# Macaron block: attention operands in two 16-bit parts on two row halves, with the weighted sum between the two max units of a key chunk

### What does this kernel compute?

```python
def attn(x):
    Q = (x @ Wq.T + bq).reshape(b, t, HQ, HD).transpose(0, 2, 1, 3)
    K = (x @ Wk.T + bk).reshape(b, t, HKV, HD).transpose(0, 2, 1, 3)
    V = (x @ Wv.T + bv).reshape(b, t, HKV, HD).transpose(0, 2, 1, 3)
    Q, K = _rope(Q, K)
    K, V = jnp.repeat(K, G, axis=1), jnp.repeat(V, G, axis=1)
    scores = jnp.einsum('bhqd,bhkd->bhqk', Q, K) / np.sqrt(HD)
    w = jax.nn.softmax(scores, axis=-1)
    return jnp.einsum('bhqk,bhkd->bhqd', w, V).transpose(0, 2, 1, 3).reshape(b, t, D) @ Wo.T + bo

x = x + 0.5 * ffn(layernorm(x))
x = x + attn(layernorm(x))
x = x + 0.5 * ffn(layernorm(x))
```

### What does the change do?

Queries and keys are split into two f16 parts (high, low) in place of three bf16 parts, and a score takes three products of parts, so 48 rows (50 with the two of the maximum) in place of 96 (98). The operands of even heads lie in partitions 0 to 63 and those of odd heads in partitions 64 to 127; keys are loaded into both halves. The order of heads and max units is such that a score matmul on one half is followed by a max matmul on the other. In a key chunk the order is now score, max, score, max, weighted sum, score, max, score, max. The negated maximum is scaled by 2^-14 and meets a row of 2^14. `Balance`, in the first tile of the first feed-forward, measures the projection weights and scales queries and keys against each other by a power of two. The projections lose the middle part: a cast on ScalarE and a subtraction on GpSimd.

```diff
+class Balance:
...
+        self.parts = [(w_qkv[:, :, 0:FQ], bias[:, 0:FQ]), (w_qkv[:, :, FQ:FA], bias[:, FQ:FA])]
...
+    def measure_queries(self, dve):
+        dve.wait_ge(self.w_in, W_DMAS * 16)
+        w, b = self.parts[0]
+        dve.tensor_reduce(self.largest[:, 0:1], w, AX.XY, ALU.max, apply_absolute_value=True).then_inc(self.measured, 1)
+
+    def measure_rest(self, dve):
+        w, b = self.parts[1]
+        dve.tensor_reduce(self.largest[:, 1:2], w, AX.XY, ALU.max, apply_absolute_value=True).then_inc(self.measured, 1)
+        for k in range(2):
+            dve.tensor_reduce(self.largest[:, 2 + k:3 + k], self.parts[k][1], AX.X, ALU.max,
+                              apply_absolute_value=True).then_inc(self.measured, 1)
+
+    def total_over_rows(self, pe, ps):
+        pe.wait_ge(self.measured, 4)
+        pe.matmul(ps[:, 0:4], self.ones, self.largest[:], start=True, stop=True).then_inc(self.summed, 1)
+
+    def take_factors(self, dve, ps):
+        dve.wait_ge(self.summed, 1)
+        dve.tensor_copy(self.total[:], ps[:, 0:4]).then_inc(self.copied, 1)
+        dve.wait_ge(self.copied, 1)
+        dve.tensor_tensor(self.size[:], self.total[:, 0:2], self.total[:, 2:4], ALU.add).then_inc(self.sized, 1)
+        dve.wait_ge(self.sized, 1)
+        dve.tensor_scalar(self.exponent[:], self.size[:].bitcast(mybir.dt.int32), 23, None,
+                          ALU.logical_shift_right).then_inc(self.exponents, 1)
+        dve.wait_ge(self.exponents, 1)
+        dve.tensor_tensor(self.half[:], self.exponent[:, 1:2], self.exponent[:, 0:1],
+                          ALU.subtract).then_inc(self.differed, 1)
+        dve.wait_ge(self.differed, 1)
+        dve.tensor_scalar(self.exponent[:, 0:1], self.half[:], 1, None, ALU.arith_shift_right).then_inc(self.halved, 1)
+        dve.wait_ge(self.halved, 1)
+        for k, sign in enumerate((1.0, -1.0)):
+            dve.tensor_scalar(self.biased[:, k:k + 1], self.exponent[:, 0:1], sign, 127.0, ALU.mult,
+                              ALU.add).then_inc(self.signs, 1)
+        dve.wait_ge(self.signs, 2)
+        dve.tensor_scalar(self.factor[:], self.biased[:], 23, None, ALU.logical_shift_left).then_inc(self.factors, 1)
+
+    def apply(self, dve, k):
+        dve.wait_ge(self.factors, 1)
+        for part in self.parts[k]:
+            dve.tensor_scalar(part, part, self.factor[:, k:k + 1].bitcast(F32), None, ALU.mult)
+
+
+def ffn(nc, name, rows, x_in, stored, src, before, dst, wt, ident, ones, neg_half, start_next, balance=None):
...
+                    if balance and isinstance(t, int) and t == 0:
+                        if c == 1:
+                            balance.measure_queries(dve)
+                        if c == 2:
+                            balance.measure_rest(dve)
+                        if c == 6:
+                            balance.take_factors(dve, out_ps[2])
+                        if c == 9:
+                            balance.apply(dve, 0)
+                        if c == 10:
+                            balance.apply(dve, 1)
...
+                    if balance and isinstance(t, int) and t == 0 and c == 4:
+                        balance.total_over_rows(pe, out_ps[2])
...
-        high = sb("high", [P, 2, NF, 2 * P], BF16)
-        rest = sb("rest", [P, 2, NF, P], F32)
-        mid = sb("mid", [P, 2, NF, 2 * P], BF16)
-        low = sb("low", [P, 2, NF, 2 * P], BF16)
+        high = sb("high", [P, 2, NF, 2 * P], F16)
+        low = sb("low", [P, 2, NF, 2 * P], F16)
...
-            def remainder(i, k):
+            def low_part(i, k):
                 dve.wait_ge(highs, i + 1)
-                after(dve, lows, i - 1)
-                nc.vector.tensor_tensor(rest[:, k % 2], feat_ps[:, 0:NF, :],
-                                        high[:, k // 2 % 2, :, (k % 2) * P:(k % 2 + 1) * P],
-                                        ALU.subtract).then_inc(rests, 1)
+                cols = slice((k % 2) * P, (k % 2 + 1) * P)
+                nc.vector.tensor_tensor(low[:, k // 2 % 2, :, cols], feat_ps[:, 0:NF, :],
+                                        high[:, k // 2 % 2, :, cols], ALU.subtract).then_inc(lows, 1)
...
-            def low_part(i, k):
-                pool.wait_ge(mids, i + 1)
-                cols = slice((k % 2) * P, (k % 2 + 1) * P)
-                nc.gpsimd.tensor_tensor(low[:, k // 2 % 2, :, cols], rest[:, k % 2], mid[:, k // 2 % 2, :, cols],
-                                        ALU.subtract).then_inc(lows, 1)
-
-            steps(pool, NSUB, [(0, root), (3, sine), (5, low_part)], unroll=RX, peel=RX)
+            steps(pool, NSUB, [(0, root), (3, sine)], unroll=RX, peel=RX)
...
-            def mid_part(i, k):
-                act.wait_ge(rests, i + 1)
-                nc.scalar.copy(mid[:, k // 2 % 2, :, (k % 2) * P:(k % 2 + 1) * P], rest[:, k % 2]).then_inc(mids, 1)
-
-            steps(act, NSUB, [(2, copy_turned), (5, high_part), (5, mid_part)], unroll=RX, peel=RX)
+            steps(act, NSUB, [(2, copy_turned), (5, high_part)], unroll=RX, peel=RX)
...
-                after(pe, rests, i)
+                after(pe, lows, i)
...
-TERMS = ((0, 0), (0, 1), (1, 0), (1, 1), (0, 2), (2, 0))
+TERMS = ((0, 0), (1, 0), (0, 1))
 SROWS = len(TERMS) * HD
 KROWS = SROWS + 2
+SLOT = P // 2
+SLOTS = P // SLOT
+ANCHOR = 2.0 ** 14
 QB = 512
 NB = T // QB
...
+ORDER = (0, 2, 1, 3)
+UNITS = [(2 * (u // 8) + 1 - u % 2, u // 2 % 4) for u in range(MU)]
+Q_DMAS = K_DMAS = len(TERMS) * SLOTS
...
-        self.q = [sb(f"q{k}", [KROWS, GH, T], BF16) for k in range(2)]
-        self.km = [sb(f"km{k}", [SROWS, T], BF16) for k in range(2)]
-        self.ks = [sb(f"ks{k}", [KROWS, T], BF16) for k in range(2)]
+        self.q = [sb(f"q{k}", [P, GH // SLOTS, T], F16) for k in range(2)]
+        self.km = [sb(f"km{k}", [P, T], F16) for k in range(2)]
+        self.ks = [sb(f"ks{k}", [P, T], F16) for k in range(2)]
...
             src = self.qk_parts[b][bass.ds(g * (GH * HD), GH * HD), part, h * QB:(h + 1) * QB]
-            sp.dma_start(self.q[k][s * HD:(s + 1) * HD, :, h * QB:(h + 1) * QB],
-                         src.rearrange("(j d) t -> d j t", d=HD)).then_inc(self.q_in[k][h], 16)
+            for slot in range(SLOTS):
+                r0 = slot * SLOT + s * HD
+                sp.dma_start(self.q[k][r0:r0 + HD, :, h * QB:(h + 1) * QB],
+                             src.rearrange("(i o d) t -> o d i t", o=SLOTS, d=HD)[slot]).then_inc(self.q_in[k][h], 16)
 
     def load_k(self, sp, G, dst, done):
         b, g = G // HKV, G % HKV
         for s, (_, part) in enumerate(TERMS):
-            sp.dma_start(dst[s * HD:(s + 1) * HD, :],
-                         self.qk_parts[b][bass.ds(g * HD + FQ, HD), part, :]).then_inc(done, 16)
+            for slot in range(SLOTS):
+                r0 = slot * SLOT + s * HD
+                sp.dma_start(dst[r0:r0 + HD, :],
+                             self.qk_parts[b][bass.ds(g * HD + FQ, HD), part, :]).then_inc(done, 16)
...
+        anchor = sb("anchor", [2, T], F16)
...
-                        sp.dma_start(q[k][SROWS + r:SROWS + r + 1, j, h * QB:(h + 1) * QB],
+                        row = j % SLOTS * SLOT + SROWS + r
+                        sp.dma_start(q[k][row:row + 1, j // SLOTS, h * QB:(h + 1) * QB],
                                      max_parts[j * (MU // GH):(j + 1) * (MU // GH), h, r, :]).then_inc(max_in[k][h], 16)
...
+            sp.wait_ge(ones_set, 1)
+            for k in range(2):
+                for slot in range(SLOTS):
+                    row = slot * SLOT + SROWS
+                    sp.dma_start(ks[k][row:row + 2, :], anchor[:]).then_inc(anchor_in, 16)
             store_max(0, 0, 0)
...
-            def maxima(m, k, h, u):
-
-                j, c = u // (QB // P), u % (QB // P)
-                after(pe, maxed, m * MU + (u - 1))
-                for half in range(T // QB):
-                    last = nc.tensor.matmul(max_ps[u % 2][:, half * QB:(half + 1) * QB],
-                                            q[k][0:SROWS, j, h * QB + c * P:h * QB + (c + 1) * P],
-                                            km[k][:, half * QB:(half + 1) * QB], start=True, stop=True)
-                last.then_inc(m_done, 1)
+            def maxima(m, k, h, u, half):
+                j, c = UNITS[u]
+                rows = slice(j % SLOTS * SLOT, j % SLOTS * SLOT + SROWS)
+                if half == 0:
+                    after(pe, maxed, m * MU + (u - 1))
+                done = nc.tensor.matmul(max_ps[u % 2][:, half * QB:(half + 1) * QB],
+                                        q[k][rows, j // SLOTS, h * QB + c * P:h * QB + (c + 1) * P],
+                                        km[k][rows, half * QB:(half + 1) * QB], start=True, stop=True)
+                if half == T // QB - 1:
+                    done.then_inc(m_done, 1)
 
             def turn_maxima(m, h, ps):
                 pe.wait_ge(maxed, m * MU + MU)
```

(127 more changed lines are left out.)

### What does the profiler show before the change?

One profiled execution on the slowest core, in us unless ns is written; L12 is line 12 of the kernel. 1 busy time (PEld: TensorE's weight loads), 2 busy tenths in 40 slices (PEclk: granted clock), 3 DMA queues, 4 the chain that ended last, 5 costly groups with the idle time before them and its releaser, 6 DMA issues. The chain is left out here.

```text
span 3517.8 us, 53208 instructions
## 1 busy us (share of the span) xinstructions
PE 3248.7 (92%) x16160; PEld 1283.3 (36%) x16160; DVE 2155.8 (61%) x2674; ACT 1710.1 (49%) x3188; POOL 933.6 (27%) x788
## 2 busy tenths in 40 slices
PE   1189999999888899999999999999998899999999
PEld 0144444444454122222222222222223344444444
DVE  9934333332577888888888888888872344333332
ACT  4434333332122377777777777777772033333332
POOL 6826444444455000000000000000002245444443
PEclk9999999999999799999999999999999999999999
DMA  3300111101334111111111111111124601100001
GB/s 96 101 34 11 39 37 41 44 33 37 87 108 122 26 36 35 34 31 35 35 33 33 32 31 35 35 35 34 33 81 153 215 13 36 36 36 36 36 24 36
DMA packets 186527, 178.06 MB, mean 51 GB/s; under 512 B 62800, under 2 KB 123472, under 8 KB 186448
## 3 DMA queue, kind: packets, MB, share of 16 engines
q1 hardware_dynamic: 186448, 177.04, 17.1%
HBM read 123.99 MB, written 52.43 MB: 50 GB/s over the span
## 5 line engine op out<-in xcount | busy, mean ns | idle before, releaser
L1149 DVE TENSOR_REDUCE at_neg_max<-at_max_ps 128x1 f32<-128x1024 f32 x1024 | 1206.1, 1219 | 227.8 <-PE at_max_ps L1039 227.7
L1139 ACT ACTIVATE at_probs<-at_score_ps 128x512 f32<-128x512 f32 x2048 | 1057.9, 603 | 348.5 <-PE at_score_ps L1057 348.5
L1039 PE MATMUL at_max_ps<-at_km,at_q 96*128 96x512 bf16 x2048 | 625.8, 387 | 15.5 <-PEq L634 9.3
L1057 PE MATMUL at_score_ps<-at_q,at_ks 98*128 98x512 bf16 x2048 | 629.1, 382 | 7.3 <-ACT at_probs L1139 5.5
L1064 PE MATMUL at_out_ps<-at_probs,at_v 128*32 128x512 f32 x4096 | 545.5, 605 | 0.1
L350 DVE TENSOR_TENSOR f_h<-f_gate,f_up_ps 128x512 f32<-128x512 f32 x256 | 175.7, 687 | 592.0 <-ACT f_gate L433 571.8
L1329 POOL TENSOR_TENSOR rows<-rows,bias 128x512 f32<-128x512 f32 x32 | 39.4, 1266 | 1601.1 <-ACTq L1268 1518.1
L433 ACT ACTIVATE f_gate<-f_gate_ps 128x512 f32<-128x512 f32 x256 | 153.0, 597 | 602.2 <-PE f_up_ps L521 602.2
L521 PE MATMUL f_gate_ps<-f_xt_hi,wt 128*128 128x512 f16 x1024 | 394.0, 385 | 22.3 <-DVE f_h L350 13.1
L483 POOL TENSOR_TENSOR f_sqsum<-f_sqsum,f_sq 128x512 f32<-128x512 f32 x224 | 283.8, 1267 | 424.0 <-ACT f_sq L440 422.1
L549 PE MATMUL f_out_ps<-wt,f_h_hi 128*128 128x512 bf16 x1024 | 390.1, 381 | 5.5 <-DVE rows L374 5.5
(11 more groups left out here) (92 smaller groups left out, 2577.7 us busy)
## 6 DMA issues: line engine op xcount, KB each, us to landing
rows<-x SPq DMA_DIRECT2D x40, 1024.0 KB, 5.7
at_q<-qk_parts SPq DMA_DIRECT2D x384, 64.0 KB, 2.1
x<-rows SPq DMA_DIRECT2D x16, 1024.0 KB, 5.1
tw_raw<-units SPq DMA_DIRECT2D x48, 256.0 KB, 2.6
rows<-x SPq DMA_DIRECT2D x32, 256.0 KB, 3.0
at_q<-at_max_parts SPq DMA_DIRECT2D x512, 1.0 KB
att<-at_out SPq DMA_DIRECT2D x256, 32.0 KB
ao_a<-att SPq DMA_DIRECT2D x8, 1024.0 KB
```

The source lines that it names most:

```text
L1039: last = nc.tensor.matmul(max_ps[u % 2][:, half * QB:(half + 1) * QB], q[k][0:SROWS, j, h * QB + c * P:h * QB + (c + 1) * P], km[k][:, hal ...
L1057: nc.tensor.matmul(score_ps[pos % RING][:], ks[k][:, kc * P:(kc + 1) * P], q[k][:, j, h * QB:(h + 1) * QB], start=True, stop=True).then_in ...
L1139: nc.scalar.activation(probs[:, kc % PBUF, j, :], score_ps[pos % RING][:], ACT.Exp, scale=HD ** -0.5).then_inc(exps, 1)
L1149: nc.vector.tensor_reduce(neg_max[:, h, u:u + 1], max_ps[u % 2][:], AX.X, ALU.max, negate=True).then_inc(maxed, 1)
```

### How long did it take before?

| | us |
|---|---|
| measured time, median of three (3522.45 to 3530.1) | 3522.47 |
| span of the profiled execution | 3517.8 |
| TensorE busy (matmul) in the span | 3248.7 (92%) |
| VectorE busy | 2155.8 (61%) |
| ScalarE busy | 1710.1 (49%) |
| GpSimd busy | 933.6 (27%) |
| TensorE busy from 1330 to 2750 us (in attention) | 1401.17 of 1420 |
| VectorE busy, same stretch | 1116.57 |
| ScalarE busy, same stretch | 988.16 |

### What was expected?

TensorE was taken to bound attention before the change, VectorE's reductions after it. From 3522 us, less 130 us in attention, less 8 us in the projections, plus 3 us for balancing, came 3387 us, between 3340 and 3440 us.

### Faster or slower?

The edit saved 3.4% of the run time.

The kernel after took 3406.11 us (median of 4 runs, 3402.85 to 3408.31) against 3523.45 us before: ratio 0.9663, 95% interval 0.9649 to 0.9677. That is 117 us or 3.4% less. The profiled execution spans 3406.5 us, 111.3 us less than the one before.

A forecast was written before the change was run, and what follows sets the result against it.

The forecast's parts named there:

- The halves overlap, as the column tiles of the weighted sum do, so TensorE is relieved: Attention: score and max matmuls run side by side; eight take about 0.9 us, TensorE needs near 2.0 us a chunk.
- The example: Weighted sum in attention: its four column tiles run side by side, 605 ns each yet 0.27 us of busy time per matmul.
- VectorE's 2.35 us then bounds the chunk: Attention: with TensorE near 2.0 us and ScalarE at 2.07 us a chunk, VectorE's two reductions of 2.35 us become the bound.
- the sum between the max units spaces them evenly: Attention: the two buffers then nearly cover the weighted sum, but the max unit behind it comes barely in time.
- 2.45 us a chunk: Attention: expected time of a key chunk against 2.80 us before, 0.35 x 496 = 174 us less.
- 0.3 us a pass for splitting the maxima: Attention, on VectorE's path: the splitting costs 0.3 us in each of 62 passes, 19 us together.
- 25 us for waits between scores and exponentials: Attention: an allowance of 25 us taken off the gain for these waits.
- 130 us were forecast: Attention: the gain expected after 174 us less 19 us for splitting the maxima and 25 us for waits.
- The last two passes stay: End of attention: these passes have no max units, so their time was expected not to change.
- The projections gain 8 us, since the rotation's sum waited for GpSimd: Projections: a GpSimd subtraction goes; the rotation's sum took 1932 ns and waited for GpSimd, so 8 us were counted gained.
- The balancing costs 3 us: First feed-forward: the balancing was expected to add about 3 us.
- The way to the other side: Attention: halves do not overlap, each matmul pays 0.1 us per change of half: about 3910 us; chance of slower 0.06.

### Why was the prediction right in its direction and size, and which steps failed?

**The main cause of the gain is that matmuls on the two row halves run side by side**; the kernel went from 3523 to 3406 us. In the kernel after a score and a max matmul start at the same time (2001.74 us both) and the pairs come 0.23 us apart, where before each of the eight took a step of 0.22 us; a key chunk fell from 2.83 to 2.56 us. With the kernel after altered so that a max matmul uses the same half as the score beside it, the time rose from 3406 to 3447 us, and with the weighted sum behind the chunk as well from 3280 to 3414 us. With the new place of the sum put alone into the kernel before, the time rose from 3526 to 3555 us. So the new place of the sum works against the gain. The Trainium skill, TensorEngine Tiling (Array Packing), section Key Properties, says that different tiles can load weights and multiply in parallel; the trace agrees, with starts in the same 0.01 us.

These runs do not switch the overlap off altogether. With score and max on the same half the eight matmuls of a chunk still stand in seven steps of 0.22 us, two of them starting together, and the 62 passes with max units still took 1370.4 us against 1452.7 us for full rows with the sum in the same place. Those 82 us are put down to that one step (a chunk of 2.62 us in place of 2.83 us) from the trace; no run takes it away. That there are half as many rows and fewer bytes to load was not tried alone either; against it stands that the step from one matmul to the next is 0.22 us with 96 and with 48 rows alike. And 34 of the 111 us between the two profiled executions do not come from attention at all but from the projections (below).

Step by step:

- *The halves overlap, as the column tiles of the weighted sum do, so TensorE is relieved.* Right, as just shown. The example mixed two counts: the 4096 records of 605 ns share 545.5 us, 0.13 us each; 0.27 us is for each of the program's matmuls, which leave two records. No term of the forecast's sum hangs on it.
- *VectorE's 2.35 us then bounds the chunk; the sum between the max units spaces them evenly; 2.45 us a chunk.* This step failed. The chunk took 2.56 us and VectorE still waited 0.20 us in it. What bound it was a ring of waits that the new place of the sum makes: score behind the sum, 0.42 us to its exponential, 1.09 us for the last two exponentials of the chunk, 0.05 us, the sum of 1.00 us that needs them, and the next score behind it: 2.56 us. The forecast did not count this ring; it had 25 us in all for waits between scores and exponentials, while 0.11 us more a chunk makes 55 us on 496 chunks. With the sum moved back behind the whole chunk, and nothing else changed, a chunk took 2.39 us, VectorE ran 16 reductions in 19.11 us with no wait for a matmul, and the kernel took 3280 us, 126 us less. With the sum left in its new place but taken of the chunk two back, the kernel took 3302 us, 105 us less: most of the cost is the wait for fresh exponentials, and not the place. VectorE's own limit was a little low too: its two reductions of a chunk take 2.39 us when nothing holds them up, not 2.35.
- *0.3 us a pass for splitting the maxima, and 25 us for waits between scores and exponentials.* The size was off. A pass took 21.33 us, which is 0.85 us above eight chunks of 2.56 us; the row of the weighted sum has 40.2 us of waits for the copy of the output, about 0.65 us a pass, which delays the ring as well. In all the 62 passes gave 103 us where 130 us were forecast.
- *The last two passes stay.* This step failed: they took 61.6 us in place of 41.8 us. They ran at a mean granted clock of 0.55 in place of 1.00 (below).
- *The projections gain 8 us, since the rotation's sum waited for GpSimd.* Right in its direction, far too small, and not by that wait: they gained 34 us, while the wait ahead of the sum stayed (1.64 us before, 1.63 us after). What fell is the sum's own time on VectorE, 826 ns in place of 1932 ns, since no GpSimd subtraction runs beside it any more. With a spare GpSimd subtraction put back alone, the sum took 1932 ns again, the projections 29.7 us more and the kernel 3429 us, 22.5 us more. The Trainium skill, SBUF — State Buffer, section SBUF: two separate sides, says that a GpSimd operation that reads SBUF and a VectorE operation with two SBUF inputs take a shared port pair in turns and the later one blocks; the trace agrees, for the subtraction of 1.39 us starts just ahead of the sum (1013.04 and 1013.17 us in the kernel before).
- *The balancing costs 3 us.* Too small to see: the projections start at 896.0 and 896.8 us in two profiles without it and at 895.2 to 898.0 us in six with it.

The total came out near the forecast (3387 against 3406 us) in part by luck, as misses cancelled: attention brought 27 us less in its passes and lost 20 us in its tail, and the projections brought 26 us more.

The way to the other side, a penalty of 0.1 us for each change of half, did not show: pairs that span both halves kept a step of 0.23 us.

### What carries over to other kernels?

When an overlap relieves the bounding engine, look at once for the ring of waits that comes next: add up, from one instance of an instruction to its next, each wait across engines. A consumer placed in the middle of an in-order queue should take data that has been ready for a whole period; the same sum in the same place, one chunk later in its data, saved 105 us. And look beside a removed operation for what it slowed on a neighbouring engine, not only for its own time.

### What did the runs show of the hardware that was not expected?

The granted clock fell in the last two passes of attention, where the max matmuls are absent. Stretches of the kernel after (stretch, length, busy and count of PE, PEld, DVE, ACT, POOL, then granted clock, DMA share, GB/s):

```profile
1160.00:2482.00 1322.00, 1170.56 (x7984) 278.73 (x7985) 1194.91 (x1115) 1058.94 (x2043) 0.00 (x0) 1.00 0.13 30
2482.00:2544.00 62.00, 55.63 (x203) 7.19 (x200) 11.32 (x9) 35.39 (x69) 0.00 (x0) 0.55 0.14 45
...
2482.00:2486.00 4.00, 2.81 (x16) 0.45 (x13) 1.30 (x2) 3.48 (x7) 0.00 (x0) 1.00 0.00 0
2486.00:2490.00 4.00, 3.53 (x17) 0.76 (x21) 1.92 (x3) 3.25 (x7) 0.00 (x0) 0.78 0.16 39
2490.00:2494.00 4.00, 3.74 (x20) 0.43 (x12) 3.52 (x3) 2.13 (x5) 0.00 (x0) 0.50 0.01 2
```

The same passes in the kernel before, in the kernel after with the sum behind, and in the kernel after with score and max on the same half:

```profile
2617.00:2659.00 42.00, 36.48 (x211) 7.89 (x209) 11.71 (x9) 34.83 (x68) 0.00 (x0) 1.00 0.23 67
```

```profile
2372.00:2414.00 42.00, 33.33 (x211) 7.62 (x209) 11.80 (x9) 35.32 (x69) 0.00 (x0) 1.00 0.21 67
```

```profile
2527.00:2579.00 52.00, 43.44 (x203) 6.78 (x201) 11.63 (x9) 35.30 (x68) 0.00 (x0) 0.76 0.16 54
```

In the kernel after the clock went from 2.4 to 1.2 GHz (1.00 to 0.50) some 6 us into these passes and stayed there to their end. It also fell in two other kernels, some 26 us into these passes: with score and max on the same half (0.76 over the 52 us), and with the spare GpSimd subtraction (0.76, 52.5 us). It kept 1.00, and the passes took 41.6 to 44.3 us, in the kernel before with the sum in either place, with the sum behind in both orders of the halves, and with the sum of the chunk two back. All three kernels in which it fell have the halves and the sum of the chunk one back between the max units. How busy TensorE was ahead of these passes does not tell them apart: 1170.56 of 1322 us in the kernel after and 1340.44 of 1367 us with the same half, where it fell, but 1185.16 of 1212 us with the sum behind, where it did not. What decides was not tried.

With score and max on the same half, the records let two score matmuls start together right behind the sum ("x2", 0.40 us), ahead of max matmuls issued earlier. Eight matmuls in seven steps are also what an overlap at the change of half would give in issue order, so which two really overlap stays open; in both readings they are on different halves.
